# Two attentions re-laid: one head in 32 partitions, its maximum as a seventeenth row of the product

### Which function is being tuned?

```python
x = x + L0_xattn(_layernorm(x), ctx_2048, ctx_2048)     # 8 heads of 16 rows each; softmax over the 256 columns
x = x + L0_ffn(_layernorm(x), ...)                      # mixture of 8 experts, top 2, and a shared expert
x = x + L1_xattn(_layernorm(x), ctx_2048, ...)          # 16 heads of 16, q and k RMS-normed
x = x + L1_ffn(_layernorm(x), weight, scale, bias)      # linear

def _L0_xattn_ref(q, k, v):        # q, k: (b, 128, 256); a head is 16 of the 128 rows
    qk = jnp.einsum('bdm,bdn->bmn', qh, kh) / 4
    sm = jax.nn.softmax(qk, axis=-1)
    return jnp.einsum('bmn,bcn->bcm', sm, vh)

def attention(q, k, v):            # L1, after q = rms_norm(linear(x)), k = rms_norm(linear(ctx))
    scores = jnp.einsum('bqhd,bkhd->bhqk', q, k) / 4
    return jnp.einsum('bhqk,bkhd->bqhd', jax.nn.softmax(scores, axis=-1), v)
```

### What does the change do?

First attention: x and the context now come from the host with every head in 32 partitions of its own: 16 rows of values, a seventeenth row (0 for x, 1 for the context), and 15 rows of zeros. Heads 0 to 3 and 4 to 7 lie side by side in the free dimension. So a product takes 17 rows and 256 columns per head, no masked copies are made, and the negated maximum is transposed in float32 and added into the seventeenth row of the queries, where the second product meets the ones of the keys. x is loaded once more, plain, for the residual. Second attention: keys and queries are spread to 32 columns a head (`k_spread`, `q_spread`), transposed in four pieces instead of two, and the maximum stands as the seventeenth value of a head; the queries' norm factor multiplies queries and maximum after the maxima are taken. The norm factor of the expert stage moves behind the gate and shared products (scales in ScalarE's functions and in the masked scores); gate and shared expert become one product. Half of the expert's second multiplication goes to ScalarE and GpSimd, weight centering to GpSimd, key scaling to ScalarE. The second value product of a head group starts after its own exponential. The orders of all engine programs are new; the cast loads go w1, w2, w3.

```diff
-        xc = each("xc", [128, 2, D])
+        xp, q_pad = each("xp", [128, C, D]), each("q_pad", [128, C, D])
+        k_pad = each("k_pad", [128, C, D])
+        x_res = each("x_res", [128, D])
+        mean_neg, shift = each("mean_neg", [128, C]), each("shift", [128, C])
         stats = {s: each(f"stats{s}", [128, 6]) for s in "PMQF"}
...
-        k_pair = each("k_pair", [128, PAIR, D])
-        q_pair = each("q_pair", [128, PAIR, D])
+        mv = {s: each(f"mv{s}", [128, 2]) for s in "MQF"}
+        ve = {s: each(f"ve{s}", [128, 1]) for s in "MQF"}
+        rstd = {s: each(f"rstd{s}", [128, 1]) for s in "MQF"}
+        ve_p, rstd_p = each("ve_p", [128, C]), each("rstd_p", [128, C])
+        xn = {s: each(f"xn{s}", [128, D]) for s in "M"}
...
-        nmax0 = each("nmax0", [128, C, H0])
-        nmax0_parts = each("nmax0_parts", [128, C, 128], bf16)
-        nmax0_rows = each("nmax0_rows", [128, D], bf16)
+        nmax0 = each("nmax0", [128, C, C, 128])
...
+        k_spread, q_spread = (each(n, [128, H1, 32]) for n in ("k_spread", "q_spread"))
+        kT, qT = each("kT", [128, GROUPS, S]), each("qT", [128, GROUPS, S])
...
+            load_x(0)
+            load_keys(0)
             sp.dma_start(consts[:, :], io["consts"]).then_inc(c_in, 16)
-            sp.dma_start(xc[1][:, :, :], io["xc"][1]).then_inc(loaded[1], 16)
+            load_x(1)
+            load_keys(1)
             sp.wait_ge(loaded[1], 16)
             sp.dma_start(kvw[:, :, :], io["kvw"]).then_inc(kv_in, 16)
             sp.dma_start(small[:, :, :], io["small"]).then_inc(small_in, 16)
             sp.dma_start(ebias[:, :], io["e_b"].to_broadcast([128, E])).then_inc(small_in, 16)
...
+            for b in range(B):
+                sp.dma_start(x_res[b][:, :], io["x"][b]).then_inc(x_in[b], 16)
...
+            def rsqrt_first(b):
+                pool.wait_ge(ln_stats["P"], nth(ln_stats["P"], b, 1))
+                P.tensor_scalar(ve_p[b][:, :], stats["P"][b][:, 2:6:3], HD / D, HD * EPS_LN, ALU.mult, ALU.add)\
+                    .then_inc(ln_eps["P"], 1)
                 pool.wait_ge(halves, 1)
-                P.tensor_tensor(rstd[s][b][:, :], ve[s][b][:, :], minus_half[:, :], ALU.pow)\
-                    .then_inc(ln_rstd[s], 1)
+                pool.wait_ge(ln_eps["P"], nth(ln_eps["P"], b, 1))
+                P.tensor_tensor(rstd_p[b][:, :], ve_p[b][:, :], minus_half[:, :], ALU.pow).then_inc(ln_rstd["P"], 1)
...
+            def root_multiples(b):
+                pool.wait_ge(ln_rstd["M"], nth(ln_rstd["M"], b, 1))
+                P.tensor_scalar(rstd_neg[b][:, :], rstd["M"][b][:, :], -1.0, None, ALU.mult).then_inc(root_neg, 1)
+                P.tensor_scalar(rstd_half[b][:, :], rstd["M"][b][:, :], 0.5, None, ALU.mult).then_inc(root_half, 1)
+                pool.wait_ge(root_half, nth(root_half, b, 1))
+                P.tensor_tensor(rstd_square[b][:, :], rstd_half[b][:, :], rstd["M"][b][:, :], ALU.mult)\
+                    .then_inc(root_square, 1)
...
+            def center_weights(n, w):
+                pool.wait_ge(mean_kept[n], 1)
+                P.tensor_tensor(w, w, w_means[n][:, :].unsqueeze(1).to_broadcast([128, C, D]), ALU.subtract)\
+                    .then_inc(w_centered[n], 1)
+            def hidden_late(b):
+                pool.wait_ge(silu_done, nth(silu_done, b, 2))
+                pool.wait_ge(third_kept, nth(third_kept, b, 4))
+                P.tensor_tensor(h_tok[b][:, 4:8, :], silu2[b][:, 4:8, :], third[b][:, :, :], ALU.mult)\
+                    .then_inc(hid_late, 1)
...
+            first_zeros()
             exponent()
-            rsqrt('P', 0)
-            rsqrt('P', 1)
+            rsqrt_first(0)
+            rsqrt_first(1)
+            shift_first(1)
             mean_weights()
-            zeros()
             load_cast(w1, 'w1', w1_cast)
-            values(0)
-            values(1)
+            spread_zeros(0)
+            load_cast(w2, 'w2', w2_cast)
+            eps_columns()
+            spread_key_ones(0)
+            zeros(0)
+            close_context(0)
+            close_context(1)
+            spread_zeros(1)
             load_cast(w3, 'w3', w3_cast)
-            load_cast(w2, 'w2', w2_cast)
             rsqrt('M', 0)
+            spread_key_ones(1)
+            root_multiples(0)
+            rms_k(0)
+            last_weights()
+            zeros(1)
             rsqrt('M', 1)
-            last_weights()
+            hidden_late(0)
+            root_multiples(1)
+            rms_k(1)
             query_weights()
-            rms_k(0)
-            rms_k(1)
-            add_o_bias(0)
+            center_weights('Q', qof[:, 0, :, :])
             rsqrt('Q', 0)
+            hidden_late(1)
             rms_q(0)
             rsqrt('Q', 1)
+            center_weights('F', fw[:, :, :])
+            add_o_bias(0)
             rms_q(1)
+            add_o_bias(1)
             add_f_bias(0)
-            add_o_bias(1)
             rsqrt('F', 0)
             add_f_bias(1)
             rsqrt('F', 1)
...
+            def norm_first(b, u):
+                act.wait_ge(shifted, 1)
+                nc.scalar.activation(q_pad[b][:, u, :], xp[b][:, u, :], ACT.Identity, bias=shift[b][:, u:u + 1],
+                                     scale=rstd_p[b][:, u:u + 1]).then_inc(normed, 1)
+            def keep_context(b):
+                act.wait_ge(ctxT_out, nth(ctxT_out, b, 1))
+                copy(val0[b][:, :, :, :].rearrange("n c h d -> n (c h d)"), ctx_banks[b][:, :]).then_inc(ctxT_kept, 1)
...
+            def scale_keys(b):
+                act.wait_ge(spread_ones, nth(spread_ones, b, 1))
+                act.wait_ge(k_rrms, nth(k_rrms, b, 1))
+                nc.scalar.activation(k_spread[b][:, :, 0:HD], heads(k_tok[b]), ACT.Identity, scale=rrms_k[b][:, :])\
+                    .then_inc(k_scaled, 1)
...
+            def keep_maxima(b):
+                act.wait_ge(nm1T_out, nth(nm1T_out, b, 2))
+                copy(flat(qT[b]), gen[b][:, :]).then_inc(nm1_kept, 1)
...
+            def keep_third(b):
+                act.wait_ge(squares_done, nth(squares_done, b, 1))
+                act.wait_ge(ups, nth(ups, b, 2))
+                for e in range(4):
+                    nc.scalar.activation(third[b][:, e, :], third_banks[1][:, e * HID:(e + 1) * HID], ACT.Identity,
+                                         scale=squared[b][:, 4 + e:5 + e]).then_inc(third_kept, 1)
...
+            def stats_first(b):
+                dve.wait_ge(loaded[b], 16)
+                V.bn_stats(stats["P"][b][:, :], xp[b][:, :, :].rearrange("p u c -> p c u")).then_inc(ln_stats["P"], 1)
+            def norm_first(b, u):
+                dve.wait_ge(ln_rstd["P"], nth(ln_rstd["P"], b, 1))
+                V.tensor_scalar(q_pad[b][:, u, :], xp[b][:, u, :], stats["P"][b][:, 3 * u + 1:3 * u + 2],
+                                rstd_p[b][:, u:u + 1], ALU.subtract, ALU.mult).then_inc(normed, 1)
+            def center(s, b):
                 dve.wait_ge(ln_var[s], nth(ln_var[s], b, 1))
                 V.tensor_scalar(xn[s][b][:, :], ln_src[s][b], mv[s][b][:, 0:1], None, ALU.subtract)\
                     .then_inc(ln_done[s], 1)
...
             def max_first(b, j, g):
+                dve.wait_ge(zeroed0, b + 1)
                 dve.wait_ge(scored0, nth(scored0, b, GROUPS * j + g + 1))
-                V.tensor_reduce(nmax0[b][:, j, PAIR * g:PAIR * g + PAIR],
-                                score_banks[b][j][g][:, :].rearrange("m (p n) -> m p n", p=PAIR), AX.X,
+                V.tensor_reduce(nmax0[b][:, j, :, ROWS_OF * g + HD:ROWS_OF * g + HD + 1],
+                                score_banks[b][j][g][:, :].rearrange("m (u n) -> m u n", u=C), AX.X,
                                 ALU.max, negate=True).then_inc(max0, 1)
...
-            def raw_first(b):
-                dve.wait_ge(pv0, nth(pv0, b, 2))
-                V.tensor_copy(raw0[b][:, :], gen[b][:, :]).then_inc(raw0_kept, 1)
+            def add_maxima(b, j):
+                dve.wait_ge(nm0T_out, nth(nm0T_out, b, j + 1))
+                at = q_pad[b][:, :, j * 128:(j + 1) * 128]
+                V.tensor_tensor(at, at, turned_banks[b][j][:, 0:D].rearrange("p (u m) -> p u m", u=C), ALU.add)\
+                    .then_inc(max_added, 1)
...
             def q1_weigh(b):
 
+                dve.wait_ge(spread_zeroed, nth(spread_zeroed, b, 2))
+                dve.wait_ge(wqk_made, 1)
...
+                V.tensor_tensor(q_spread[b][:, :, 0:HD], heads(q_tok[b]), heads(wqk), ALU.mult)\
+                    .then_inc(q_weighted_done, 1)
+            def scale_queries(b):
                 dve.wait_ge(q_rrms, nth(q_rrms, b, 1))
-                V.scalar_tensor_tensor(q_weighted[b][:, :], q_tok[b][:, 0:D], rrms_q[b][:, :], wqk[:, :], ALU.mult,
-                                       ALU.mult).then_inc(q_weighted_done, 1)
-            def pair_second_queries(b):
+                dve.wait_ge(max1, nth(max1, b, 4))
```

(251 more changed lines are left out.)

672 lines of the change are left out of this document (252 added, 420 removed).

### What did one profiled run look like?

The page is one execution under the profiler, slowest core; times in us unless marked ns, Lnnn a source line. Parts: engine busy times, 40 slices in busy tenths (PEclk is TensorE's granted clock), DMA queues, the critical chain, the costliest instruction groups (busy, mean ns, idle before and its releaser), DMA issues.

```text
span 71.8 us, 1673 instructions; the slowest of 8 cores (70.3 to 71.8 us)
## 1 busy us (share of the span) xinstructions
PE 63.6 (88%) x621; PEld 40.6 (57%) x621; DVE 51.6 (72%) x152; ACT 34.5 (48%) x89; POOL 16.5 (23%) x45
## 2 busy tenths in 40 slices
PE   3997999599999999999999938999997999998840
PEld 1343333365444468759765815668565976785830
DVE  4454999999133527999989999338976599588750
ACT  0089450498749836186836587302169206802200
POOL 2044970000000130029801703004030000071910
PEclk9999999999999999999999999559999999999999
DMA  0928823999999993000000000000000000000022
GB/s 0 264 84 198 214 70 129 205 180 169 160 167 240 359 218 116 14 0 5 0 0 0 0 0 0 0 9 0 0 0 0 0 9 0 0 9 0 5 73 78
DMA packets 2169, 5.34 MB, mean 74 GB/s; under 512 B 368, under 2 KB 880, under 8 KB 2160
## 3 DMA queue, kind: packets, MB, share of 16 engines
q1 hardware_dynamic: 1728, 3.65, 17.4%
q0 software_dynamic: 432, 1.57, 13.8%
HBM read 6.54 MB, written 0.26 MB: 95 GB/s over the span
## 4 chain that ended last, share of the span: by engine, by line
DVE 38%; PE 33%; ACT 10%; issue 10%; DMA 4%; SPq 1%; DVEq 0%; ACTq 0%
DVE nmax L615 7%; DVE h_tok L694 6%; ACT probs L441 5%; DVE nmax L728 5%; PE gen L987 4%; DMA consts<-in_consts 4%; PE sc L926 4%; PE sc L1098 3%; DVE rec L743 3%; PE gen L1059 2%; DVE probs L762 2%; PE gen L1053 2%; DVE silu L685 2%; PE up L1154 2%; ACT probs L475 1%
## 5 line engine op out<-in xcount | busy, mean ns | idle before, releaser
L615 DVE TENSOR_REDUCE nmax<-sc 128x2 f32<-128x512 f32 x12 | 7.4, 682 | 1.1 <-PE sc L926 1.1
L886 PE MATMUL sc<-idle 128*128 128x512 bf16 (+1 forms) x17 | 6.0, 471 | 1.2 <-DVE idle L572 1.2
L926 PE MATMUL sc<-k_pair,xnP 32*128 32x512 f32 x24 | 5.9, 630 | 0.4 <-ACT k_pair L399 0.4
L728 DVE TENSOR_REDUCE nmax<-sc 128x4 f32<-128x512 f32 x6 | 3.9, 685 | 1.7 <-PE sc L1098 1.5
L295 POOL TENSOR_SCALAR veM<-mvM 128x1 f32<-128x1 f32 x2 | 0.4, 188 | 20.5 <-DVE mvM L557 20.5
L987 PE MATMUL gen<-probs,val 128*32 128x256 f32 x64 | 4.3, 385 | 0.2 <-ACT probs L441 0.2
L870 PE MATMUL sc<-kvw,ctxT 128*128 128x256 f32 x16 | 4.3, 391 | 0.0
L962 PE MATMUL up<-q_pair,xc 32*128 32x512 f32 x12 | 3.8, 620 | 0.0
L441 ACT ACTIVATE probs<-sc 128x512 f32<-128x512 f32 x6 | 3.3, 614 | 1.1 <-PE sc L973 1.1
L886 PEld LDWEIGHTS sc<-idle 128*128 128x128 bf16 x17 | 1.9, 117 | 3.4 <-issue 1.9
L332 POOL TENSOR_TENSOR probs<-x,rows 128x256 f32<-128x256 f32 x2 | 1.5, 726 | 10.0 <-DVE x L755 10.0
(11 more groups left out here) (200 smaller groups left out, 169.9 us busy)
## 6 DMA issues: line engine op xcount, KB each, us to landing
w<-in_w POOLq DMA_DIRECT2D x3, 512.0 KB, 11.3
qof<-in_qof SPq DMA_DIRECT2D x1, 768.0 KB, 9.3
rows<-in_rows SPq DMA_DIRECT2D x1, 768.0 KB, 11.2
xc<-in_xc SPq DMA_DIRECT2D x2, 256.0 KB, 2.9
kvw<-in_kvw SPq DMA_DIRECT2D x1, 512.0 KB, 4.7
small<-in_small SPq DMA_DIRECT2D x1, 264.0 KB, 5.0
rows<-in_rows SPq DMA_DIRECT2D x1, 256.0 KB, 7.3
out_y<-probs SPq DMA_DIRECT2D x2, 128.0 KB, 1.8
```

The lines of the kernel that those rows point to most:

```text
L615: V.tensor_reduce(nmax0[b][:, j, PAIR * g:PAIR * g + PAIR], score_banks[b][j][g][:, :].rearrange("m (p n) -> m p n", p=PAIR), AX.X, ALU.ma ...
L728: V.tensor_reduce(nmax1[b][:, 4 * r:4 * r + 4], second_banks[b][r][:, :].rearrange("p (h n) -> p h n", h=4), AX.X, ALU.max, negate=True).t ...
L886: mm(out[:, 0:columns], idle[:, 0:128], idle[:, 0:columns], start=True, stop=True)
L926: mm(score_banks[b][j][g][:, :], pair_rows(xn["P"][b], g)[:, j * 128:(j + 1) * 128], pair_rows(k_pair[b], g)[:, :, :].rearrange("r p n -> ...
```

### What were the times without the change?

| | us |
|---|---|
| median of 3 runs | 73.95 (73.88 to 74.36) |
| the profiled execution | 73.62 |
| its span on the slowest core (core 5) | 71.8 |
| spans of all cores | 70.3 to 71.8 |
| PE busy in the span | 63.6 (88%) |
| DVE busy | 51.6 (72%) |
| ACT busy | 34.5 (48%) |
| POOL busy | 16.5 (23%) |
| chain that ended last, share of DVE / PE / ACT / issue | 38% / 33% / 10% / 10% |

### What was expected?

Bounds in turn: the load-VectorE-ScalarE chain, then VectorE and TensorE nearly full, then engine hops in the second attention. Gains of 1.4, 2 and 0.3 us, less 0.4, took 73.95 to 70.6 us, range 68.7 to 73.9.

### Did it help?

Run time went up by 20.4%.

The changed kernel took 90.26 us (median of 4 runs, 88.05 to 92.36), the kernel before 73.91 us on the same chip: a ratio of 1.204, 95% interval 1.193 to 1.215. The metric is set by the slowest core. The median span over all cores of all runs, which the experiments quote beside it, is 85.2 us for the changed kernel and 70.9 us for the kernel before.

A forecast was written before the change was run, and what follows sets the result against it.

The forecast's parts named there:

- The start: Up to about 27 us: masked copies and the second batch's norm leave, first scores 0.7 us earlier; together 1.4 us gained.
- The middle: 27 to 50 us: VectorE sheds nearly 4 us of expert products, scaling, centering and waiting; TensorE limits the gain to 2 us.
- GpSimd's longer queue: GpSimd's queue of operations grows longer, which takes 0.4 us back from the summed gain of 3.7 us.
- Second attention and tail: After 50 us: dropped splits and copies nearly cancel against wider transposes and a later second product; 0.3 us gained, tail unchanged.
- The way to the other side: Full queues, 0.77 MB more, w3 last behind GpSimd's memsets: experts 3 us late, 74.8 us; slower by over 1%: 0.12.

### Why was the prediction wrong?

The forecast was 70.6 us with a chance of 0.80 for faster; measured were 90.26 us beside 73.91 us. The main cause is TensorE's clock: with the changed kernel's score products run over 32 partitions instead of 17 (zeros in the rest) and with 13 dummy products at the start instead of 7, it took 77.90 us. Below, "with the clock restored" means this kernel; its times are those of its slowest core in one execution. The steps of the forecast, one by one:

- **No term for the clock: this is the miss.** The sum counted operations, columns and waits, and took the product times of the kernel before as given. The change cut the score products from 32 partitions of each group to 17 and removed dummy products, matmuls that only keep TensorE busy. At the same columns, TensorE's granted clock was then 0.50 (1.2 GHz) from about 8 us to past 25 us, though the engine was 80 to 100% busy, and fell again in the second attention. A product over `kvw` that nobody had changed took 517 ns instead of 391. With the 32 partitions and 13 dummy products at the start back, the time fell from 90.26 to 77.90 us: three quarters of the loss (a ratio of 1.056 instead of 1.204). The height is the main part: with 13 dummy products it alone makes 77.90 us of 89.48, with 7 it makes 82.39 us of 90.26. Of that 11.6 us, 9.4 belong to the first attention: with 32 partitions there only, it was 80.04 us. The 13 dummy products alone gave 89.48 us, 0.8 us less than the changed kernel, because one core of eight stayed slow; the median core gained 3.4 us (85.2 to 81.8).
- The Trainium skill, "TensorE: Matmul & The Clock Gate", Part 1, says that "the default state is throttled, and activity releases the throttle". The runs agree: with 7 dummy products and 17 partitions the score products of the slowest core took 629 ns or more, every one of them, and with the clock restored 374 ns at the median. The same page, in "Why this matters for your kernels", advises to keep TensorE busy without gaps; with 13 dummy products and 17 partitions it was busy for 12 us of 12 at 0.50, most of its products over 17 partitions in each group, so being busy did not suffice.
- **The start, 1.4 us gained by 27 us, 0.7 of it by earlier first scores: wrong.** Even with the clock restored, the first maxima were taken at 8.16 us instead of 7.30, and the first batch's sum after its attention came at 24.40 us instead of 23.73: 0.7 us lost, 2.1 us off the forecast. In the changed kernel x landed at 4.1 us instead of 3.6, the constants at 5.5 instead of 3.9 (the padded keys are queued ahead of them), and the statistics grew from 0.43 to 0.70 us. This took the place of the masked copies on the chain. With the clock restored, and then in the kernel before:

```profile
8.16 2.49 DVE L714 TENSOR_REDUCE nmax<-sc 128x2 f32<-128x512 f32 x4 [0.29 <-PE sc L1042]
...
24.40 0.42 DVE L736 TENSOR_TENSOR x<-gen,x_res 128x256 f32<-128x256 f32 x1 [0.60 <-PE gen L1091]
```

```profile
7.30 1.89 DVE L615 TENSOR_REDUCE nmax<-sc 128x2 f32<-128x512 f32 x3 [1.14 <-PE sc L926]
...
23.73 0.42 DVE L644 TENSOR_TENSOR x<-gen,xc 128x256 f32<-128x256 f32 x1 [0.94 <-PE gen L1003]
```

From DVE's and PE's timelines of the changed kernel:

```profile
4.11 0.70 DVE L673 BATCH_NORM_STATS2 statsP<-xp 128x6 f32<-128x512 f32 x1 [4.11 <-DMA xp<-in_xp]
...
5.49 1.12 PE L999 MATMUL gen<-consts,k_pad 128*128 128x128 f32 x4 [1.44 <-DMA consts<-in_consts]
...
8.79 2.48 DVE L714 TENSOR_REDUCE nmax<-sc 128x2 f32<-128x512 f32 x4 [1.06 <-PE sc L1042]
```

- **The middle, 2 us gained: wrong by 3.6 us.** From the first batch's sum to the second batch's expert sum it takes 25.8 us with the clock restored (24.40 to 50.21) instead of 24.2 (23.73 to 47.91). VectorE did lose the work that the forecast listed, but the second batch now comes later. With the clock restored its value products start at 28.3 us, behind the keys, norm and gate of the first batch, instead of 23.6; its first sum is ready at 33.1 us instead of 30.4, and its expert sum at 50.2 instead of 47.9. The new order is a reason that the traces suggest; no run put it back. VectorE's operations beside GpSimd's, told below, are another. The rows with the clock restored (PE, then DVE):

```profile
28.31 1.93 PE L1075 MATMUL gen<-probs,val 128*32 128x256 f32 x32
```

```profile
33.10 0.42 DVE L736 TENSOR_TENSOR x<-gen,x_res 128x256 f32<-128x256 f32 x1
...
39.87 1.20 DVE L759 SCALAR_TENSOR_TENSOR masked<-rank,score 128x8 f32<-128x8 f32 x1
...
50.21 0.42 DVE L794 TENSOR_TENSOR x<-gen,x 128x256 f32<-128x256 f32 x1 [2.29 <-PE gen L1143]
```

and in the kernel before:

```profile
23.62 1.07 PE L987 MATMUL gen<-probs,val 128*32 128x256 f32 x16
```

```profile
30.37 0.42 DVE L644 TENSOR_TENSOR x<-gen,xc 128x256 f32<-128x256 f32 x1
...
47.91 0.42 DVE L700 TENSOR_TENSOR x<-gen,x 128x256 f32<-128x256 f32 x1 [2.32 <-PE gen L1059]
```

- **GpSimd's longer queue, 0.4 us: its kind and its size were missed.** With the operation that waits for the last load moved back in GpSimd's queue, and the second batch's norm multiples moved ahead, the kernel took 78.43 us beside 77.90: no gain. What the queue costs shows on VectorE: in the second batch's gate two operations on 8 and 64 values took 1.20 and 0.76 us instead of 0.17 and 0.22 while GpSimd worked, and the weighting of its queries, over 256 values, 1.29 us where the first batch's took 0.42. All three lie on the chain of this core and have like durations on the seven others (on one, `squared` took 1.11 us in place of `masked`); the kernel before has 0.17, 0.22 and 0.48 us. Together that is 2.4 us, an estimate from these durations, since no run took the overlaps away. The Trainium skill, "SBUF — State Buffer", section "Who interferes with whom", states that a VectorE instruction with two SBUF inputs contends with a GpSimd instruction that reads SBUF; the trace agrees, as `masked` reads `rank` and `score` from SBUF and ran beside GpSimd's `qof` from 39.8 us.
- **Second attention and tail, 0.3 us gained: wrong.** With the clock restored the way from the second batch's expert sum to the end is 23.3 us (50.2 to 73.5) instead of 21.6 (47.9 to 69.5). 1.7 us are lost there, 2.0 us off the forecast; 1.1 of them come after the last maximum, where the queries are scaled, transposed again and the second product starts anew for all groups. The stretched weighting of the queries lies ahead of it.
- **The way to the other side, 74.8 us by late loads: the time did come out longer, but not by this.** With the clock restored the expert weights did load late (issued from 10.0 to 14.2 us, landed at most 15.4 us later), but their first product, at 30.4 us, waited only 0.16 us, for none of them. A later load, `rows`, did hold GpSimd for 3.38 us and lay on the chain; with the operation that waits for it moved back in the queue the time did not fall (78.43 us), so what it costs stays open.

```profile
33.51 1.27 POOL L435 TENSOR_TENSOR fw<-qof,rows 128x512 f32<-128x512 f32 x1 [3.38 <-DMA rows<-in_rows]
```

So the loss has two parts: about 12 us of clock by the metric (10 us on the median core, 85.2 to 75.1), shown by undoing its two causes, and 4.1 us of the changed order and path, placed by the traces at about 2.3 us up to the second batch's expert sum and 1.7 us behind it, but not undone one by one. Why the height of a product counts for the clock, no run here shows.

### What carries over to other kernels?

A change that makes products smaller without making them fewer, in partitions here, can lower TensorE's clock and slow every other product on the engine; check it by the time of a product that was not changed. Padding a 17-partition product to the full group of 32 with zeros cost no column and gave back 7.9 to 11.6 us of 90. When the slowest of eight cores sets the time, look at the median core too: 13 dummy products gave it 3.4 us where the metric showed 0.8. Work taken off a full engine can come back in other ways: here the second batch came later, and three VectorE operations ran stretched beside GpSimd's, two of them beside the weight centering that the change had moved there.

### What was unexpected of the hardware?

TensorE stayed at its low clock while it was busy for 12 us of 12. The height of the score products, 17 or 32 partitions at the same columns, changed the granted clock. The clock that 13 dummy products had raised was lost on all eight cores between 8 and 16 us when 17-partition products followed, and kept past 34 us when 32-partition ones did. The cores of one execution differ: with 7 dummy products and 32 partitions three cores had the low clock until about 22 us, and on four the median score product already ran at full clock (374 ns). An operation of VectorE on 8 values took 1.2 us instead of 0.17 beside one of GpSimd. The clock row shows 1.00 until a core's first record, also where sixteen value products take 1.87 us, just as they do at a recorded 0.50; at full speed they take 1.00 to 1.07.
